# Up-projection of a mixture of Kronecker experts: 32-row matrices in four row groups, a swapped copy of x in place of block-diagonal copies, and the probability applied in the gather's eviction

## The diff under test

Stage 1 multiplies one vector at a time: 32-row stationary matrices, in four row groups, taken straight from `xT` or from `xT_swap`, a copy in which neighbouring groups of 32 rows are exchanged. GpSimd makes that copy in 32 instructions of 32 x 512, which wait only for `xT`. Nothing is zeroed for it and ScalarE makes no copies of x. Stage 1 has 32 matmuls a tile in place of 16. The gather takes A and B in turn (even units A by ScalarE, odd units B by VectorE), and VectorE multiplies by the probability as it evicts B. The eviction between the stages becomes a plain copy, ScalarE for even tiles and VectorE for odd ones. The low parts of the weights are packed into all 128 rows with no zeros, so their matmuls have 64 rows, and the gather's matmuls are put in another order. The buffer between the loop's second eviction and Gelu is no ring any more.

```diff
-        up_lo = [region_t[:, 2048:3072].bitcast(BF16), region_t[:, 3072:4096].bitcast(BF16)]
+        up_lo = [region_t[:, 2048:2560].bitcast(BF16), region_t[:, 2560:3072].bitcast(BF16)]
-        x_bd = lambda t: region_r[:, (t % 4) * 512:(t % 4) * 512 + 512]
-        t_in = lambda t: region_r[:, 2048 + (t % 2) * 512:2560 + (t % 2) * 512]
-        hb_in = lambda t: region_r[:, 3072 + (t % 2) * 512:3584 + (t % 2) * 512]
+        xT_swap = region_r
+        t_in = lambda t: shared[:, (t % 2) * 512:(t % 2) * 512 + 512]
+        hb_in = lambda t: region_h[:, (t + 1) * 512:(t + 2) * 512] if t + 1 < TILES else region_r[:, 0:512]
...
# GpSimd: low parts, in split_rest
-            pool.tensor_tensor(src, src, (hm if n < 2 else lo)[tb][part, :], ALU.subtract
-                               ).then_inc(split_pool, 1)
+            if n < 2:
+                pool.tensor_tensor(src, src, hm[tb], ALU.subtract).then_inc(split_pool, 1)
+            else:
+                halves = lambda ap: ap.rearrange("p (c h f) -> p c h f", c=16, h=2)
+                low, high = halves(src)[0:64, :, 0, :], halves(src)[64:128, :, 1, :]
+                link(pool.tensor_tensor(low, low, lo[tb][0:64, :].rearrange("p (c f) -> p c f", c=16), ALU.subtract))
+                pool.tensor_tensor(high, high, halves(hm[tb])[64:128, :, 1, :], ALU.subtract).then_inc(split_pool, 1)
...
# GpSimd: copies of x
-            for b in range(TILES // 2):
-                if b >= 2:
-                    pool.wait_ge(s1_pe, 2 * b - 2)
+            for k in range(CHUNKS):
                 for g in range(4):
-                    dst, src = x_block(b, g, g % 2)
-                    pool.tensor_copy(dst, src).then_inc(xbd_pool, 1)
-                pool.wait_ge(xbd_pool, 4 * b + 4)
+                    q = g + 1 - 2 * (g % 2)
+                    pool.tensor_copy(xT_swap[32 * g:32 * g + 32, k * W:(k + 1) * W],
+                                     xT[32 * q:32 * q + 32, k * W:(k + 1) * W]).then_inc(swap_ready, 1)
+                    pool.wait_ge(swap_ready, 4 * k + g + 1)
             for part in range(3):
                 if part == 0:
-                    pool.wait_ge(xbd_ready, TILES // 2)
+                    pool.wait_ge(s1_pe, TILES)
...
# ScalarE: the loop
-            for b in range(2, TILES // 2 + 2):
-                if b < TILES // 2:
-                    x_blocks_out(b)
-                for t in (2 * b - 4, 2 * b - 3):
+            for j in range(TILES + 2):
+                t = j
+                if t < TILES and t % 2 == 0:
+                    act.wait_ge(s1_pe, t + 1)
+                    if t >= 2:
+                        act.wait_ge(s2_pe, t - 1)
+                    copy(t_in(t), banks[:, t % 3, :]).then_inc(t_act, 1)
+                t = j - 2
+                if t >= 0:
                     act.wait_ge(hb_ready, t + 1)
...
# VectorE: gather and loop
+            for v in range(16):
+                dve.wait_ge(g_pe, 2 * v + 2)
+                b = 4 * (v % 2) + 2
+                dve.tensor_tensor(g_b.rearrange("p (m c k) -> p c m k", c=64, k=2)[:, 4 * v:4 * v + 4, :, :],
+                                  banks[:, b:b + 2, :].rearrange("p b (c m k) -> p (b c) m k", c=2, k=2),
+                                  spread(prob[:, 0:256].rearrange("p (m k) -> p m k", k=2), 1, 4), ALU.mult
+                                  ).then_inc(g_dve, 1)
...
-                    dve.tensor_tensor(t_in(t).rearrange("p (m c) -> p m c", m=8),
-                                      banks[:, t % 3, :].rearrange("p (m c) -> p m c", m=8),
-                                      spread(prob[:, t * 8:(t + 1) * 8], 2, 64), ALU.mult).then_inc(tbd_ready, 1)
+                    dve.tensor_copy(t_in(t), banks[:, t % 3, :]).then_inc(t_dve, 1)
                 t = j - 1
                 if t >= 0:
                     dve.wait_ge(s2_pe, t + 1)
-                    if t >= 2:
-                        dve.wait_ge(h_ready, t - 1)
...
# TensorE: gather
-                tb = u // 16
-                for ci in range(4):
-                    col = 4 * (u % 16) + ci
+                tb, v = 1 - u % 2, u // 2
+                for r in range(2):
+                    outs = lambda h, g: banks[32 * g:32 * g + 32, 2 * (u % 4) + h, r * 256:(r + 1) * 256]
+                    for h in range(2):
+                        col = 4 * v + 2 * h + r
+                        for g in range(4):
+                            pe.matmul(outs(h, g), up_hm[tb][:, col * 32:(col + 1) * 32],
+                                      oh_up_T[:, g * 256:(g + 1) * 256], start=True, stop=False)
                     for g in range(4):
-                        o = banks[32 * g:32 * g + 32, 2 * (u % 4) + ci // 2, (ci % 2) * 256:(ci % 2) * 256 + 256]
-                        rhs = oh_up_T[:, g * 256:(g + 1) * 256]
-                        pe.matmul(o, up_hm[tb][:, col * 32:(col + 1) * 32], rhs, start=True, stop=False)
-                        ins = pe.matmul(o, up_lo[tb][:, col * 32:(col + 1) * 32], rhs, start=False, stop=True)
+                        for h in range(2):
+                            rows = slice(64 * h, 64 * h + 64)
+                            ins = pe.matmul(outs(h, g), up_lo[tb][rows, v * 64 + r * 32:v * 64 + r * 32 + 32],
+                                            oh_up_T[rows, g * 256:(g + 1) * 256], start=False, stop=True)
                 ins.then_inc(g_pe, 1)
# TensorE: stage 1
-                        for P in range(2):
-                            rows = slice(64 * P, 64 * P + 64)
+                        at = t * 128 + (m // 2) * 32
+                        for g in range(4):
+                            rows = slice(32 * g, 32 * g + 32)
                             ins = pe.matmul(banks[rows, t % 3, m * 64:(m + 1) * 64],
-                                            x_bd(t)[rows, m * 64:(m + 1) * 64],
+                                            (xT if m % 2 == g % 2 else xT_swap)[rows, at:at + 32],
                                             gb[rows, m // 2, m % 2, :], start=True, stop=True)
```

More of the change, by code:

```diff
@@ L159, in flamingo_kernel @@
         up_hm = [region_t[:, 0:1024].bitcast(BF16), region_t[:, 1024:2048].bitcast(BF16)]
-        up_lo = [region_t[:, 2048:3072].bitcast(BF16), region_t[:, 3072:4096].bitcast(BF16)]
+        up_lo = [region_t[:, 2048:2560].bitcast(BF16), region_t[:, 2560:3072].bitcast(BF16)]
         xT = region_x
-        x_pair = lambda b: region_r[:, (b % 2) * 1024:(b % 2) * 1024 + 1024]
-        x_bd = lambda t: region_r[:, (t % 4) * 512:(t % 4) * 512 + 512]
-        t_in = lambda t: region_r[:, 2048 + (t % 2) * 512:2560 + (t % 2) * 512]
-        hb_in = lambda t: region_r[:, 3072 + (t % 2) * 512:3584 + (t % 2) * 512]
+        xT_swap = region_r
+        t_in = lambda t: shared[:, (t % 2) * 512:(t % 2) * 512 + 512]
+        hb_in = lambda t: region_h[:, (t + 1) * 512:(t + 2) * 512] if t + 1 < TILES else region_r[:, 0:512]
         u_bd = lambda t: region_t[:, (t % 2) * 1024:(t % 2) * 1024 + 1024]
@@ L222, in flamingo_kernel @@
                                                    sem("bias_ready"))
-        tables_up = sem("tables_up")
         m_stats, m_ln, m_lnT_pe, m_lnT, m_xt = (sem("m_stats"), sem("m_ln"), sem("m_lnT_pe"),
@@ L228, in flamingo_kernel @@
         g_pe, g_act, g_dve = sem("g_pe"), sem("g_act"), sem("g_dve")
-        xbd_ready, s1_pe, tbd_ready, s2_pe, hb_ready, h_ready = (
-            sem("xbd_ready"), sem("s1_pe"), sem("tbd_ready"), sem("s2_pe"), sem("hb_ready"), sem("h_ready"))
+        s1_pe, t_act, t_dve, s2_pe, hb_ready, h_ready = (
+            sem("s1_pe"), sem("t_act"), sem("t_dve"), sem("s2_pe"), sem("hb_ready"), sem("h_ready"))
         fold_ready, split_act, split_dve, split_pool, split_zero = (
@@ L233, in flamingo_kernel @@
         mv_ready = sem("mv_ready")
-        xbd_pool, down_bias = sem("xbd_pool"), sem("down_bias")
+        swap_ready, down_bias = sem("swap_ready"), sem("down_bias")
         da_pe, da_act, da_dve, db_pe, db_act, db_dve = (sem("da_pe"), sem("da_act"), sem("da_dve"),
@@ L266, in split_cast @@
             src = raw[:, tb * 2048:(tb + 1) * 2048]
+            part_of = lambda h: src.rearrange("p (c h f) -> p c h f", c=16, h=2)[64 * h:64 * h + 64, :, h, :]
+            lo_of = lambda h: lo[tb].rearrange("p (c f) -> p c f", c=16)[64 * h:64 * h + 64]
             if stage == 1:
@@ L270, in split_cast, with split_rest @@
                 act.wait_ge(split_pool, tb + 3)
[L271 to L278, removed]
-            pool.wait_ge(split_act, (1, 2, 4, 6)[n])
-            pool.tensor_tensor(src, src, (hm if n < 2 else lo)[tb][part, :], ALU.subtract
-                               ).then_inc(split_pool, 1)
[L283 to L287, removed]
+            if stage < 2:
+                part = slice(64 * stage, 128)
+                act.activation(hm[tb][part, :], src[part, :], ACT.Copy).then_inc(split_act, 1)
+            elif stage == 2:
+                act.activation(lo_of(0), part_of(0), ACT.Copy).then_inc(split_act, 1)
+            else:
```

(60 more changed lines are left out.)

## What the kernel has to compute

```python
logits = x_flat @ W_router.T                     # 512 x 64
vals, idx = top_k(logits, 2)
probs = softmax(vals)
xs = x_flat.reshape(-1, 32, 32)
Ag, Bg = A[idx], B[idx]                          # gathered per vector and pick
Y = einsum('nkoi,nij,nkpj->nkop', Ag, xs, Bg)    # A . x . B^T, 64 x 64
out = einsum('nkop,nk->nop', Y, probs)           # sum of the two picks, weighted
h = gelu(out.reshape(-1, 4096) * scale + bias)
```

## Where the time went without the edit

| what | value |
|---|---|
| time, median of 3 runs | 562.98 us (560.08 to 569.04) |
| time of the profiled execution | 560.96 us |
| its span in the profile | 558.9 us |
| mean granted TensorE clock | 0.934 of full speed |
| busy: TensorE matmul, weight load | 445.8 us (80%), 359.3 us (64%) |
| busy: VectorE, ScalarE, GpSimd | 390.4, 313.1, 228.0 us |
| gather, first to last matmul | 134.1 to about 162.2 us |
| loop over tiles | 162.2 to about 234 us |

### One profiled run, no edit

The page is one execution under the profiler, slowest core; times in us unless marked ns, Lnnn a source line. Parts: engine busy times, 40 slices in busy tenths (PEclk is TensorE's granted clock), DMA queues, the critical chain, the costliest instruction groups (busy, mean ns, idle before and its releaser), DMA issues. The chain is left out here.

```text
span 558.9 us, 17254 instructions
## 1 busy us (share of the span) xinstructions
PE 445.8 (80%) x7134; PEld 359.3 (64%) x7134; DVE 390.4 (70%) x1010; ACT 313.1 (56%) x616; POOL 228.0 (41%) x457
## 2 busy tenths in 40 slices
PE   1687587547995598794998988889897759999995
PEld 1466453347995588653887877777685636677754
DVE  3678487745773477595898989887687667777732
ACT  3496666345664578686626252544788655556430
POOL 4458855480012334795011113123556426454333
PEclk9998799957997889996899999989899998999998
DMA  7920000000033700002000000001110000100010
GB/s 203 229 63 27 21 0 2 1 1 1 5 73 84 153 5 5 4 2 74 4 4 1 4 3 3 2 2 41 34 39 20 2 0 2 38 20 21 21 37 21
DMA packets 19565, 17.71 MB, mean 32 GB/s; under 512 B 1472, under 2 KB 18240, under 8 KB 18848
## 3 DMA queue, kind: packets, MB, share of 16 engines
q1 hardware_dynamic: 19488, 16.61, 11.8%
HBM read 14.51 MB, written 2.10 MB: 30 GB/s over the span
## 5 line engine op out<-in xcount | busy, mean ns | idle before, releaser
L554 ACT ACTIVATE region_a<-banks 64x512 f32<-64x512 f32 (+2 forms) x74 | 64.4, 951 | 75.8 <-PE banks L1383 56.5
L528 POOL TENSOR_TENSOR region_a<-region_h 128x512 f32<-128x512 f32 x32 | 40.0, 1268 | 43.8 <-DVE region_h L1096 43.7
L496 POOL COPY region_r<-region_x 32x256 f32<-32x256 f32 x64 | 25.2, 393 | 78.8 <-PE banks L1294 75.9
L1383 PE MATMUL banks<-shared,region_x 128*128 128x128 bf16 x256 | 44.8, 219 | 6.4 <-DVE region_a L992 4.8
L1013 DVE TENSOR_TENSOR region_t<-banks,prob 64x512 f32<-64x512 f32 x64 | 44.0, 688 | 5.7 <-PE banks L1405 4.3
L537 POOL TENSOR_TENSOR x_res<-x_res,w_att 128x128 f32<-128x128 f32 x32 | 14.6, 455 | 80.3 <-DVE w_att L1023 79.7
L1383 PE MATMUL banks<-shared,region_a 128*128 128x128 bf16 x256 | 44.8, 219 | 0.0
L1383 PE MATMUL banks<-shared,region_r 128*128 128x128 bf16 x256 | 44.8, 219 | 0.0
L1312 PE MATMUL banks<-region_r,region_a 64*64 64x64 f32 x1024 | 29.0, 233 | 16.7 <-issue 16.3
L1294 PE MATMUL banks<-region_h,region_r 64*64 64x64 f32 x1024 | 40.2, 227 | 1.5 <-issue 1.5
L1294 PEld LDWEIGHTS banks<-region_h,region_r 64*64 64x64 f32 x1024 | 37.3, 144 | 2.0 <-issue 2.0
(11 more groups left out here) (212 smaller groups left out, 1282.8 us busy)
## 6 DMA issues: line engine op xcount, KB each, us to landing
x_res<-in_x SPq DMA_DIRECT2D x8, 256.0 KB, 8.6
region_h<-in_ctx SPq DMA_DIRECT2D x8, 256.0 KB, 4.2
region_a<-in_w_down_router SPq DMA_DIRECT2D x2, 1024.0 KB, 9.6
region_t<-in_ctx SPq DMA_DIRECT2D x8, 256.0 KB, 2.8
out_x<-x_res SPq DMA_DIRECT2D x8, 256.0 KB, 2.3
region_h<-in_b_up SPq DMA_DIRECT2D x2, 512.0 KB, 8.2
region_h<-in_a_up SPq DMA_DIRECT2D x2, 512.0 KB, 11.5
region_t<-in_a_down SPq DMA_DIRECT2D x2, 512.0 KB, 6.0
```

The lines of the kernel that those rows point to most:

```text
L496: pool.tensor_copy(dst, src).then_inc(xbd_pool, 1)
L528: pool.tensor_tensor(h_s(k)[:, part], h1_s[:, part], h2_s[:, part], ALU.add).then_inc(ff["h"], 1)
L554: return act.activation(dst, src, ACT.Copy)
L1383: ins = pe.matmul(banks[:, v % 4, oi * 128:(oi + 1) * 128], part[i][:, tb, 4 * v + oi, :], ohT, start=(i == 0), stop=(i == 2))
```

## Measured

Slower: a run takes 6.4% more time than it did.

The changed kernel takes 595.75 us (median of 4 runs, 593.32 to 599.55), the kernel before 561.53 us beside it: 1.0639 times as long, 95% interval 1.0581 to 1.0696. The profiled execution of the changed kernel took 595.22 us and spans 593.2 us, 34.3 us more than the span before.

The account below looks back on a forecast made before the run. The prediction saw TensorE busy throughout the gather and the loop's tiles at 1.86 us, with a wait of the copies on stage 1. Sum: 563 - 4 (gather) - 1 (loop) - 1 (ahead of the gather) = 557 us, between 543 and 569.

Parts of the forecast that it names:

- The step that failed is the loop's: Loop: stage 1 doubles to 64 records, the copies' wait becomes matmul time, and the loop saves 0 to 2 us.
- The 19 ns: Loop: stage 2's pace, 30 records in 0.57 us with four quadrants in turn, taken for the new tile's 96 records.
- The tile of 1.86 us: Loop's quiet half before the change: 1,243 matmul records make 19.4 tiles of 64 in 36 us.
- The gather was forecast to save 4 us: Gather: a unit falls from 0.875 to 0.75 us, as half of its matmuls shrink to 64 rows.
- The eviction with the probability: Gather: the multiplying eviction bounds two units at about 1.4 us, 691 ns for 512 columns, doubled.
- The microsecond hoped for ahead of the gather: Ahead of the gather: split subtractions on GpSimd and the missing zeroing may give another microsecond.
- The one with 572 us: Loop's DMA half: TensorE's issue keeps up worse with the extra matmuls, adding 10 us; no chance of its own given.
- The one with 545 us: Loop: four row groups pass at about 13 ns, kernel near 545 us; no chance of its own given.

## Afterwards

### Why the prediction was wrong

The forecast was 557 us, a gain of 6 us; measured was a loss of 34 us. The step that failed is the loop's: "at 19 ns the new tile takes 96 x 19 = 1.83 us on TensorE, hardly less than 1.86". The 19 ns were read from one run of 30 records within a stage. Within such a run the new stage 1 was even faster, at 14 ns a record, so the size of the matrices was not the error; the error was to take the pace of a run for the pace of the loop.

**The main cause: the loop goes by the number of TensorE's instructions.** Over quiet stretches TensorE passes about 35 matmul records a microsecond (28 to 29 ns each), with one weight load per record, in the kernel before (34.5) as in the changed one (35.2). It stops about every 128 records, for mostly 0.4 to 0.7 us before and 0.8 to 1.5 us after, waiting for nothing that the trace names but "issue"; once in the same 3.6 us one 16 KB packet of the instruction queue comes in. Between the stops a tile of the changed kernel takes 1.69 us, with them 2.73. Stage 1 with 32-row matrices has 64 records a tile in place of 32, 1,024 more in all, and 1,024 records at 35 a microsecond are 29 us. The loop grew by 25.8 us, from 71.0 to 96.8. With half of stage 1's matmuls left out the loop fell to 68.5 us; with all of them kept but half of the columns left out it took 100.8 us, at half the granted clock, where a tile between stops takes 2.07 us and the pace is still 35.4 records a microsecond. So the number counts; the time in the array, which is shorter than the time from tile to tile in both, does not. That loading is what holds TensorE back is read from packets and stops, and no record names it as the releaser: in the quiet part each restart lies 2.2 to 2.8 us behind the start of a packet in both kernels, and where a packet comes 5 to 6 us late, beside data transfers, TensorE stands still until 2.7 to 3.0 us behind it. A packet itself takes about 1 us; what fills the rest is open.

**The tile of 1.86 us was read rightly and explained wrongly.** The prediction put it to ScalarE's and GpSimd's copies of x and saw TensorE with room to spare. It was 64 records at 29 ns: TensorE's supply already set the pace. Taking the copies away could give little: with as many records as before and no copies the loop is 68.5 us against 71.0, and that run also leaves out columns. The rows showed it: 1,243 records in 36 us are 29 ns each, and at that pace a new tile of 96 takes 2.8 us and the loop is some 25 to 30 us longer.

**The gather was forecast to save 4 us and lost 10.8.** "Half of its matmuls shrink to 64 rows and could run eight at a time" held as far as it went, but each change between 128-row and 64-row matmuls costs 0.12 us at full clock, four times in a unit. A unit (32 matmuls) took 1.13 us where 0.875 was measured before and 0.75 forecast. With half as many switches and the same matmuls it took 0.89 us and the gather 31.4 us in place of 38.9; the two numbers leave about 0.65 us for a unit without switches, by estimate. By estimate neither that nor the forecast 0.75 us could have been had: 32 records in 0.75 us are 43 a microsecond, and in no run did TensorE pass more than about 38 over any 20 us, so a unit would take at least 0.84 us. The old gather, at 36.5 records a microsecond, was already close to this pace. The Trainium skill, "TensorEngine Tiling (Array Packing)", section "Tiling Modes", says that changing the tiling mode drains TensorE; the trace agrees, with weight loads pausing 0.20 to 0.21 us at each such change in the run with half as many switches. Of the 10.8 us the longer units are 8.2. A further 1.4 us is a new wait of the loop's first matmul for VectorE's last eviction, and 1.3 us come from the granted clock, which was 0.50 in the first 3.5 us of the new gather and 1.00 in those of the old one.

**The eviction with the probability was priced too high.** It was put at about 1.4 us; it takes 1,226 ns, as the plain copy of the same size did (1,225), so the multiplication is free there.

**Smaller terms.** The microsecond hoped for ahead of the gather did not come: it begins at 134.0 us, at 134.1 before. The part behind the loop is 2.2 us shorter, which was not forecast.

**The rivals named in the prediction.** The one with 572 us (issue keeps up worse with more matmuls) had the right mechanism in too small a place: it was put into the stretch with data transfers, at 10 us. The quiet stretch pays most: about 21 tiles at 2.73 us in place of 1.85 are some 18 of the 25.8 us, by estimate. The one with 545 us (four row groups pass at about 13 ns a record) had its condition nearly met, at 14 ns between stops, and the time went the other way, as that pace does not last.

With half of stage 1's matmuls left out and the gather's switches halved the kernel took 565.1 us in one run, the kernel before 566.15 us on that chip: the two causes together make up the loss, as far as one run of each can tell.

### What to carry to other kernels

Read TensorE's pace over a stretch of many microseconds, records by time, before you count on the pace of one burst: where idle times on issue come about every 128 matmul records, more and smaller matmuls cost by their number, and fewer instructions are what helped here. Put matmuls of one row size together; each change of row size costs 0.12 us here, so it has to be paid for by long runs on either side, and what the smaller matmuls save is lost where the pace of 35 to 38 records a microsecond is reached first. A copy that another engine makes off to the side may look like the wait in a loop and yet be covered by TensorE's own.

### What the runs showed of the hardware that was not expected

Beside data transfers TensorE stood still for about 6 us at a time. In the loop of the kernel before it did so twice while the DMA engines were busy with data, in these rows of its order of time:

```profile
174.03 0.49 PE L1312 MATMUL banks<-region_r,region_a 64*64 64x64 f32 x8 [6.32 <-issue]
...
194.43 0.71 PE L1312 MATMUL banks<-region_r,region_a 64*64 64x64 f32 x16 [6.11 <-issue]
```

In the changed kernel the longest such stop was 6.9 us. In each of these stops the packet of instructions came late: 9.0 to 9.4 us behind the one before it, where 3.4 to 4.2 us are usual; TensorE passed 181 to 250 records more after that earlier packet, stood still, and restarted 2.7 to 3.0 us behind the late one. In the changed kernel 224 data packets and none of instructions began between 171.3 and 179.4 us; the next instruction packet is in the row of 179.4 to 183 us, and TensorE restarted at 182.52:

```profile
q1 hardware_dynamic: 224, 1.56, 82.3%
...
q8 instruction: 1, 0.02, 2.3%
```

That the data hold the instructions up is argued from their falling together; no run took the transfers away. During each of these stops the granted clock fell to 0.50, and it stood there for 7 to 10 us.

With 32-column matmuls in stage 1 the clock rose briefly at about 188 us and then not again in the loop: 0.50 over 212 to 240 us, with TensorE busy 23.7 of 28 us. With 64-column matmuls in their place it was 0.96 over 212 to 262 us, with TensorE busy 35.9 of 50 us. With the instructions as the limit, half of the columns and the lower clock together cost the loop 4 us (100.8 against 96.8). Why the clock stayed low is open.
